# Accumulating gathers for V, and a reordered prologue, in a recommendation kernel on one core

### Which function is being tuned?

```python
e = jnp.stack([tbl_0[ids[:, 0]], ..., tbl_25[ids[:, 25]]], axis=1)   # 1024 x 26 x 32, float32
x1 = einsum('bik,bjk,hij->bhk', e, e, W1) + b1[None, :, None]        # 128 outputs
x2 = einsum('bik,bjk,hij->bhk', x1, e, W2) + b2[None, :, None]
z = concatenate([x1, x2], axis=1).sum(axis=-1)
h = concatenate([z, dense_ctx], axis=1)                              # dense_ctx: 1024 x 16
h = maximum(h @ W_top1 + b_top1, 0.0)                                # 272 -> 512
h = maximum(h @ W_top2 + b_top2, 0.0)                                # 512 -> 256
y = h @ W_top3                                                       # 256 -> 1
```

### What was edited?

U's rows are added into V by the transfers themselves: two rounds of three indirect transfers with `compute_op=ALU.add`, the second after the first has landed, eight of tile 1's gathers between them. VectorE only scales V and copies three columns' rows. V's first terms follow right behind U on TensorE, and cover all 128 partitions. The input `small` is split in two, and the part with `w1a`, `w1b`, `mult`, `minus` and `numbers` is loaded ahead of the tables. The one-hot ring has 9 places; VectorE makes nine one-hots, turns tile 0's first fields, forms the products of their group and then makes the other 31. The split of the dense input comes after V. ScalarE's queue issues the first write of each stage of U. TensorE does 14 products of zeros ahead of the first product of w1f. The loads of `dense` and `top1d` come ahead of that of `top`, and each table is loaded in two parts.

```diff
@@ -50,9 +50,10 @@
 TURNS = ((0, PICK0), (PICK1, 23), (23, F))
 SLICES = 8
 PICK_ROWS = 125
-RING = 7
-BEFORE_V = 3
-V_AFTER = ((0, 1), (2, 3), (4, 5), (6, 7), (8,))
+TABLE_PARTS = ((0, 112), (112, PICK_ROWS))
+RING = 9
+BEFORE_V, BETWEEN_V = 5, 13
+WARM = 14
 
 TOP3_AT = 3
 TILES = B // P
...
@@ -294,7 +295,15 @@
         PRE = len(USTAGES) * len(UQ) + len(VSTEPS)
 
         UPARTS = [[(r // F, max(r, r0), min(r + F, r1)) for r in range(r0 // F * F, r1, F)] for _, r0, r1 in USTAGES]
+        VPARTS = ((0, 0, JN[0]), (1, 0, 10), (1, 10, JN[1]))
         WRITES = [sum(len(UPARTS[s]) for s in range(b, len(USTAGES), 4)) for b in range(4)]
+
+        def u_part(s, n):
+            g, r0, _ = USTAGES[s]
+            p, a, b = UPARTS[s][n]
+            row, j = (g * HALF + p) * HALF, a - p * F
+            dst = udram[row:row + HALF, j * H:(j + b - a) * H].rearrange("q (j h) -> j q h", h=H)
+            return dst, stage[s % 4][a - r0:b - r0, :].rearrange("j (q h) -> j q h", h=H)
 
         @block.sync
         def _(sp):
...
@@ -303,32 +312,32 @@
             for g in range(2):
                 cols = slice(g * HALF * H, (g + 1) * HALF * H)
                 sp.dma_start(w2[:, cols], io["w2"][:, cols]).then_inc(w2_loaded[g], 16)
+            sp.dma_start(first_all[:], io["first"]).then_inc(first_loaded, 16)
             for i in range(n_pick):
-                sp.dma_start(table[:, i * SLICES:(i + 1) * SLICES, :],
-                             tables[PICK0 + i].rearrange("(p s) k -> p s k", s=SLICES)).then_inc(table_loaded, 16)
+                for p0, p1 in TABLE_PARTS:
+                    sp.dma_start(table[p0:p1, i * SLICES:(i + 1) * SLICES, :],
+                                 tables[PICK0 + i].rearrange("(p s) k -> p s k", s=SLICES)[p0:p1]
+                                 ).then_inc(table_loaded, 16)
             sp.dma_start(idx1[:], io["idx1"]).then_inc(idx_loaded[1], 16)
+            sp.dma_start(vidx[:], io["vidx"]).then_inc(vidx_loaded, 16)
+
+            sp.wait_ge(zeroed, 1)
+            sp.dma_start(udram[UROWS:UROWS + 1, :].rearrange("o (j h) -> (o j) h", h=H), zero[0:F, :]
+                         ).then_inc(uzero_written, 16)
             sp.dma_start(small_all[:], io["small"]).then_inc(small_loaded, 16)
-            sp.dma_start(vidx[:], io["vidx"]).then_inc(vidx_loaded, 16)
-
-            sp.wait_ge(zeroed, 1)
-            sp.dma_start(udram[UROWS:UROWS + 1, :].rearrange("o (j h) -> (o j) h", h=H), zero[:]
-                         ).then_inc(uzero_written, 16)
-
-            for s, (g, r0, _) in enumerate(USTAGES):
+
+            for s in range(len(USTAGES)):
 
                 sp.wait_ge(pre_free, len(UQ) * (s + 1))
-                for p, a, b in UPARTS[s]:
-                    row, j = (g * HALF + p) * HALF, a - p * F
-                    dst = udram[row:row + HALF, j * H:(j + b - a) * H].rearrange("q (j h) -> j q h", h=H)
-                    src = stage[s % 4][a - r0:b - r0, :].rearrange("j (q h) -> j q h", h=H)
-                    sp.dma_start(dst, src).then_inc(u_written[s % 4], 16)
-
-            sp.wait_ge(hot_ready, n_pick * SLICES)
-            sp.dma_start(top_all, io["top"]).then_inc(top_loaded, 16)
+                for n in range(1, len(UPARTS[s])):
+                    sp.dma_start(*u_part(s, n)).then_inc(u_written[s % 4], 16)
 
             sp.wait_ge(pre_free, PRE)
             for x, name in zip(dense, ("dense", "top1d")):
                 sp.dma_start(x, io[name]).then_inc(dense_loaded, 16)
+
+            sp.wait_ge(hot_ready, n_pick * SLICES)
+            sp.dma_start(top_all, io["top"]).then_inc(top_loaded, 16)
 
             for n in range(TILES):
 
...
@@ -367,14 +376,21 @@
             pool.wait_ge(uzero_written, 16)
             for b in range(4):
                 pool.wait_ge(u_written[b], 16 * WRITES[b])
-            for c in range(2):
-                for t in range(2):
+            pool.wait_ge(pre_free, PRE)
+
+            def add_to_v(t):
+                for c, j0, j1 in VPARTS:
                     nc.gpsimd.indirect_dma_start(
-                        out=other[c][t], out_offset=None, in_=udram,
+                        out=V[:, (V0[c] + j0) * H:(V0[c] + j1) * H], out_offset=None, in_=udram,
                         in_offset=bass.IndirectOffsetOnAxis(ap=vidx[:, 2 * c + t:2 * c + t + 1], axis=0),
-                        element_offset=J0[c] * H,
-                    ).then_inc(v_gathered[c][t], 16)
-            gather(1, positions[BEFORE_V:])
+                        element_offset=(J0[c] + j0) * H, compute_op=ALU.add,
+                    ).then_inc(v_added[t], 16)
+
+            add_to_v(0)
+            gather(1, positions[BEFORE_V:BETWEEN_V])
+            pool.wait_ge(v_added[0], 16 * len(VPARTS))
+            add_to_v(1)
+            gather(1, positions[BETWEEN_V:])
             for n in range(2, TILES):
 
                 pool.wait_ge(turned[-1], n - 1)
...
@@ -403,7 +419,10 @@
                 last = nc.vector.memset(prod[n][:, :, ONE_ROW:ONE_ROW + 1], 1.0)
             last.then_inc(preset, 1)
 
-            dve.wait_ge(table_loaded, 16 * n_pick)
+            dve.wait_ge(first_loaded, 16)
+            nc.vector.tensor_tensor(small["w1a"], small["w1a"], small["w1b"], ALU.add).then_inc(w1r_ready, 1)
+
+            dve.wait_ge(table_loaded, 16 * n_pick * len(TABLE_PARTS))
             for k in range(3):
                 last = nc.vector.tensor_copy(parts[:, :, k, :], table)
                 last.then_inc(table_step, 1)
...
@@ -456,8 +462,8 @@
                 if s:
                     dve.wait_ge(turned[1], n + 1)
                     dve.wait_ge(turned[2], n + 1)
-                if n == 0:
-                    dve.wait_ge(pick_ready, n_pick if s else 3)
+                if s and n == 0:
+                    dve.wait_ge(pick_ready, n_pick)
                 nc.vector.tensor_copy(
                     near[s][:, 0:2 * U_HALF * HALF].rearrange("p (u f) -> p u f", f=HALF),
                     emb[:, n * 2 * U_HALF:(n + 1) * 2 * U_HALF, s * HALF:(s + 1) * HALF]).then_inc(near_ready[s], 1)
...
@@ -527,40 +533,42 @@
                             dve.wait_ge(split_step, 3 * n + 2)
                 last.then_inc(dense_ready, 1)
 
-            for i in range(n_pick):
-                make_hot(i)
+            make_hots(0, RING)
             turn(0, 0)
             bring_near(0, 0)
+            for h in range(2):
+                products(0, 0, h)
+            make_hots(RING, n_pick * SLICES)
             turn(0, 1)
             turn(0, 2)
             bring_near(0, 1)
             for h in range(2):
-                for g in range(4):
+                for g in range(1, 4):
                     products(0, g, h)
 
-            split_dense()
-
-            dve.wait_ge(pre_free, PRE)
-            step = 0
+            dve.wait_ge(small_loaded, 16)
+            nc.vector.tensor_tensor(small["z1a"], small["z1a"], small["z1b"], ALU.add).then_inc(zw_ready, 1)
+            dve.wait_ge(zw_ready, 1)
+            for c in range(2):
+                half = small["z1a"][:, c * H:(c + 1) * H]
+                nc.vector.tensor_scalar(half, half, small["zmult"][:, c:c + 1], None, ALU.mult)
+            nc.vector.tensor_tensor(small["xa"], small["xa"], small["xb"], ALU.add).then_inc(zw_ready, 1)
+            dve.wait_ge(zw_ready, 2)
+            nc.vector.tensor_tensor(small["z1a"][:, H:], small["z1a"][:, H:], small["xa"][:, H:], ALU.add)
+            nc.vector.tensor_scalar(cin_bk[:], small["cin_b"], float(K), None, ALU.mult).then_inc(zw_ready, 1)
+
+            dve.wait_ge(v_added[1], 16 * len(VPARTS))
             for c in range(2):
                 n = RN[c]
-                v = V[0:n, V0[c] * H:(V0[c] + JN[c]) * H]
+                v3 = V[0:n, V0[c] * H:(V0[c] + JN[c]) * H].rearrange("r (j h) -> r j h", h=H)
                 m = small["mult"][0:n, V0[c]:V0[c] + JN[c]].unsqueeze(2).to_broadcast([n, JN[c], H])
-                v3 = v.rearrange("r (j h) -> r j h", h=H)
-                for t in range(2):
-                    dve.wait_ge(v_gathered[c][t], 16)
-                    nc.vector.tensor_tensor(v, v, other[c][t][0:n, :], ALU.add).then_inc(v_step, 1)
-                    dve.wait_ge(v_step, step + t + 1)
-                last = nc.vector.tensor_tensor(v3, v3, m, ALU.mult)
-                if c == 0:
-                    last.then_inc(v_ready, 1)
-                    step += 2
-                    continue
-                last.then_inc(v_step, 1)
-                dve.wait_ge(v_step, step + 3)
-
-                lower, upper = (v3[:, f:f + 2 * len(PAIRED) - 1:2, :] for f in PAIRED[0])
-                nc.vector.tensor_copy(upper[0:n - LOW], lower[LOW:n]).then_inc(v_ready, 1)
+                nc.vector.tensor_tensor(v3, v3, m, ALU.mult).then_inc(v_step if c else v_ready, 1)
+            dve.wait_ge(v_step, 1)
+
+            lower, upper = (v3[:, f:f + 2 * len(PAIRED) - 1:2, :] for f in PAIRED[0])
+            nc.vector.tensor_copy(upper[0:n - LOW], lower[LOW:n]).then_inc(v_ready, 1)
+
```

(94 more changed lines are left out.)

### What did one profiled run look like?

How to read it: one execution, slowest core, us unless ns; L and a number is a source line. 1 busy time by engine, 2 the same in 40 slices (tenths; PEclk the granted TensorE clock), 3 DMA queues, 4 the chain that set the end, 5 groups by cost and what they waited for, 6 DMA issues and landing times.

```text
span 292.7 us, 6400 instructions
## 1 busy us (share of the span) xinstructions
PE 264.5 (90%) x2450; PEld 240.1 (82%) x2450; DVE 157.9 (54%) x611; ACT 159.9 (55%) x496; POOL 178.3 (61%) x176
## 2 busy tenths in 40 slices
PE   0999999299259999999999999999999999999996
PEld 0444766299259999999999999999999999999995
DVE  7039967949999958326902962294249307800000
ACT  3263443856104857286657647673857276656603
POOL 4778716778897777777777777777777760000000
PEclk9999999779887999999999999999999999999999
DMA  7997765980100001100200020011001100100010
GB/s 234 259 290 205 203 164 190 388 333 9 29 6 17 13 14 24 29 15 16 37 16 12 15 37 17 15 20 33 15 12 29 25 17 0 27 0 2 0 26 1
DMA packets 20425, 20.45 MB, mean 70 GB/s; under 512 B 3889, under 2 KB 18848, under 8 KB 19627
## 3 DMA queue, kind: packets, MB, share of 16 engines
q1 hardware_dynamic: 14277, 11.35, 14.1%
q0 software_dynamic: 5952, 7.35, 9.3%
q10 hardware_dynamic: 166, 1.35, 1.4%
HBM read 14.81 MB, written 5.22 MB: 68 GB/s over the span
## 4 chain that ended last, share of the span: by engine, by line
PE 72%; DMA 9%; ACT 8%; DVE 6%; SPq 2%; issue 2%; DVEq 0%; ACTq 0%
PE tps L783 35%; PE z_bank L802 19%; DMA w<-in_top1d 5%; PE tps L832 4%; DVE V L552 3%; ACT mov L601 3%; PE tps L755 3%; PE tps L731 3%; ACT late L645 3%; DMA w<-in_w 2%; DMA udram<-scratch 2%; PE near L745 2%; PE z_bank L745 2%; SPq L324 2%; PE m_bank L850 1%
## 5 line engine op out<-in xcount | busy, mean ns | idle before, releaser
L355 POOL DMA_INDIRECT rows<-in_tbl,idx x168 | 174.0, 1036 | 53.5 <-issue 50.9
L783 PE MATMUL tps<-mov,prod 128*127 128x112 f32 (+1 forms) x1024 | 119.1, 278 | 6.7 <-DVE prod L482 6.0
L783 PEld LDWEIGHTS tps<-mov,prod 128*127 128x127 f32 (+1 forms) x1024 | 116.4, 194 | 10.2 <-issue 8.1
L621 ACT COPY T<-tps 127x272 f32<-127x272 f32 (+1 forms) x128 | 46.1, 365 | 39.6 <-PE tps L783 33.9
L802 PE MATMUL z_bank<-T,V 127*128 127x128 f32 (+1 forms) x464 | 56.7, 285 | 8.9 <-DVE V L554 5.6
L802 PEld LDWEIGHTS z_bank<-T,V 127*128 127x128 f32 (+1 forms) x464 | 55.4, 200 | 9.2 <-issue 9.2
L601 ACT COPY mov<-emb 32x208 f32<-32x208 f32 x128 | 47.6, 372 | 15.7 <-DVE emb L449 14.3
L490 DVE TENSOR_TENSOR prod<-near,emb 128x32 f32<-128x32 f32 (+4 forms) x320 | 39.8, 194 | 0.0
L482 DVE TENSOR_TENSOR prod<-near,emb 128x640 f32<-128x640 f32 (+4 forms) x80 | 38.3, 516 | 0.0
L497 DVE TENSOR_TENSOR prod<-near,emb 128x208 f32<-128x208 f32 (+1 forms) x64 | 16.8, 263 | 37.5 <-PE tps L783 37.1
L449 DVE STREAM_TRANSPOSE emb<-rows 128x448 f32<-128x448 f32 (+2 forms) x24 | 13.5, 603 | 36.0 <-DMA rows<-in_tbl,idx 36.0
(11 more groups left out here) (59 smaller groups left out, 171.9 us busy)
## 6 DMA issues: line engine op xcount, KB each, us to landing
udram<-scratch SPq DMA_DIRECT2D x22, 169.0 KB
rows<-in_tbl,idx POOLq DMA_INDIRECT x168, 2.3
w<-in_w SPq DMA_DIRECT2D x2, 832.0 KB, 6.8
late<-pids_dram ACTq DMA_DIRECT2D x1, 1280.0 KB, 10.5
late<-in_top SPq DMA_DIRECT2D x1, 1028.0 KB, 11.6
small<-in_small SPq DMA_DIRECT2D x1, 793.5 KB, 12.8
cross<-T SPq DMA_DIRECT2D x8, 84.5 KB
T<-in_tbl SPq DMA_DIRECT2D x5, 125.0 KB
```

The source lines that it names most:

```text
L355: nc.gpsimd.indirect_dma_start(out=rows[par][:, f * K:(f + 1) * K], out_offset=None, in_=tables[f], in_offset=bass.IndirectOffsetOnAxis(ap ...
L621: last = nc.scalar.copy(dst[:, :, :, u0:u0 + EVAC], src)
L783: last = nc.tensor.matmul(tps[bk][0:RN[c], v * w:(v + 1) * w], prod[h][:, u, R0[c]:R0[c] + RN[c]], mov[h][:, u, :, :], start=True, stop=True)
```

### How fast was the old version?

| | |
|---|---|
| time, median of 3 runs | 293.91 us |
| the profiled execution's own time | 294.55 us |
| its span in the trace | 292.7 us |
| TensorE matmul busy | 264.5 us, 90% |
| VectorE busy | 157.9 us, 54% |
| ScalarE busy | 159.9 us, 55% |
| GpSimd busy | 178.3 us, 61% |
| waits: GpSimd for the writes of U | 7.1 us |
| waits: TensorE's z for V on VectorE | 5.6 and 3.3 us |

### What happened to the run time?

Run time went up by 2.1%.

The changed kernel took 300.42 us, the median of 4 runs (298.06 to 301.92), against 294.04 us (293.65 to 294.34) for the kernel before: a ratio of 1.021 (1.013 to 1.029). Faster was forecast, 285.2 us; it is slower by 2.1%. The profiled execution took 299.01 us, with a span of 296.8 us, 4.1 us more than before; the trace therefore accounts for 4.5 of the 6.4 us by which the medians differ, and what set apart the two executions near 301.9 us was not profiled.

What follows compares the result with a forecast made beforehand. TensorE was taken to bound steady state, VectorE's chain the first 98 us; V at 73.5, split to 80, products to 88.2 put the second T at 89.5, 8.7 us sooner: 285.2 us, 8 in 10 between 281.5 and 290.0.

Steps and rivals of the forecast that it cites:

- the landing of the second round: V's second round of adding transfers, behind eight gathers: estimated to land at 65 to 70 us, 68 used.
- The start: GpSimd's first addition into V: estimated from 43 us, where U's rows started at 44.86 before.
- The length: V's two rounds from 43 us: first landed at 53 to 57, second at 65 to 70; a round at most some 10.
- The rest of the sum: After landing at 68: V ready 73.5, split ends 80, half a tile's products 88.2, second T about 89.5.
- the last leg: Half a tile's products end at 88.2; with 1 us allowed, second T starts about 89.5 in place of 98.21.
- The way that came true: Adding so slow the second round lands after 80 us, second T past 100, time 296 us; slower given 0.06.
- The split behind V: Dense input's split, 6.35 us, moves behind V on VectorE: first z no longer waits for it, tile 1's products do.

### Why was the prediction wrong?

**The main cause.** Letting the transfers add U's rows into V made V's data come later than VectorE could have added them itself. With that one part taken back, four plain gathers at once and VectorE adding, and all else of the change kept, the kernel took 285.98 us in place of 300.42, and beat the 294.61 of the kernel before. In the changed kernel VectorE stood still for 25.4 us until the last row landed at 81.8 and finished V at 87.2; with plain gathers it did not wait for them, began its additions at 56.7 and finished V at 72.2. The change saved VectorE 10.0 us of additions and made it begin 25.1 us later: 15 us net for V. The second T moved by 12.8 us and the time by 14.4. A second cause, the long run of one-hots that held GpSimd up, was worth 7.8 us by itself (below); with either one taken back the kernel was under the time of the kernel before, by 2.9% and by 0.7%.

**The step that failed: the landing of the second round.** The forecast had both additions' data at 68 us; they landed at 81.8, 13.8 us later. It went wrong in two terms.

- *The start, 6.3 us.* GpSimd was taken to issue the first addition at 43; it did at 49.3. U's writes were not what held it: one of the gathers queued ahead lasted 10.39 us instead of 0.94, until VectorE's 31 one-hots in an unbroken run were over (46.41; the gather ended at 46.53). With the same operations on VectorE, product operations set between the one-hots, no gather beside them and ahead of the additions took over 1.1 us, the first addition left at 41.3, and the kernel took 292.6 us, 7.8 us less. When fewer gathers stood ahead, the first addition itself lasted 10.41 us. Before, no run had more than 15 one-hots, and GpSimd was idle from 37.7 to 44.9, waiting for U's writes; the new order put a run of 31 where tile 1's gathers now stand. The prediction had no such term in that stretch, though it allowed for slow descriptors elsewhere. The Trainium skill (SBUF — State Buffer, "Who interferes with whom") has operations like these `tensor_scalar` ones able to contend with GpSimd for a shared port that the first to issue holds for its whole instruction, and "A bandwidth-pool intuition that's wrong (but worth ruling out)" has the blocked side go on some 115 ns after VectorE's end. The 0.12 us between 46.41 and 46.53 agree; that the block lasts over many instructions in a row is what these traces add. They show the hold and what ends it, and not the port itself.
- *The length, 7.5 us.* From first issue to last landing 25 us were allowed, 32.5 were needed. At a full DMA share the adding transfers moved 205 GB/s in the first round (172 to 221 in the second) and plain gathers of the same rows 412 to 414. Plain rounds in the same places took 9.4 to 10.4 us from issue to landing, the second adding round 16.7.

The hold could have been read, in small, from the kernel before. VectorE made 15 one-hots in a row there, from 27.11 to 33.33, and a gather of GpSimd's reads:

```profile
31.38 2.07 POOL L355 DMA_INDIRECT rows<-in_tbl,idx  x1 [0.30 <-issue]
```

It is the third gather begun inside that run, 2.07 us long, and it ends at 33.45, 0.12 us after the run.

**Why the rate alone is not the answer.** With plain transfers left in two rounds, and VectorE adding, the kernel took 298.8 us, 1.7 us less than with the adding ones. The second round was still issued only at 65.8, behind eight gathers, its DMA engines idle before it, and VectorE's additions came back on top. Plain transfers don't need rounds, since each lands in a buffer of its own, and sent all at once they bring the 14 us; the adding ones go to the same bytes of V, and the program has the second round wait for the first. So the accumulating gathers cost this kernel their half rate and their order together. How much plain rounds would bring with no gathers between them was not tried.

**The rest of the sum held, the last leg in part by luck.** From the landing on, the lengths were right: scaling and copy 5.4 us (5.5 forecast), the split 6.5 (6.35), products of half a tile 8.3 (8.29). The second T came at 102.3, which is 12.8 us past the forecast of 89.5: the 13.8 us of the late landing, less about 1 us that had been allowed for small operations. But the products were not alone in front of it. A second path, of almost the same length, ended last: ScalarE copies tile 1's transposed rows (94.7 to 97.8), only then takes tile 0's z, and tile 0's dense layers follow on TensorE. The forecast had no such path. With plain gathers at once it shows: V came 1.3 us before its forecast of 73.5 and half a tile's products ended at 87.0, but the second T started only at 89.5, because the dense layers ran at a granted clock of 0.50 after 4.0 us without products (the first took 3.79 us in place of 2.05). That this kernel then took 285.98 us, so near the 285.2 forecast, owes something to these two errors cancelling. Every later tile followed at 27.4 us, as before, and the span of the changed kernel grew by exactly the delay of its second T, 4.1 us.

**The way that came true.** The strongest way to a slower kernel was named with its condition and price: adding so slow that the second round lands past 80 us, 296 us. It landed at 81.8, the second T came at 102.3, past the 100 that went with it, and the time was 300.4 us. The price was 4.4 us too low, and the condition was met only with the held gather's help: with the one-hots broken up and the adding transfers kept, the last row landed at 73.4 and the kernel took 292.6 us, so slow adding by itself did not reach it. That way got a chance of only 6%, because the range of the landing was set from plain copies with a few microseconds added, and no row of the kernel before showed an adding transfer at all.

**The split behind V** was forecast to delay tile 1's products, and did. With the split put back ahead of V the kernel took 298.07 us, a few microseconds less at most and not clear of the runs' spread: what then ended last was z, which waits for the same late V and, after 16 us without products, started at a granted clock of 0.50.

### What carries over to other kernels?

Work moved off an engine into a transfer is paid in arrival time: compare when the data must be there with when it will be, and treat the rate of a kind of transfer that no row shows as unknown, not as that of a plain copy. Where the program makes one round of additions wait for the other, as here, the overlap is lost as well. And an order that gives VectorE one long run of one-source 16-bit operations should be read against GpSimd's queue in the same stretch: breaking the run, with no work removed, was worth 7.8 us here.

### What did the runs show of the hardware that was not expected?

- Indirect gathers from DRAM that add into SBUF moved 205 GB/s at a DMA share of 1.00, plain ones of the same rows 412 to 414. GpSimd's issue of one took 1.53 to 1.57 us in the changed kernel, that of a plain one in its place 0.94.
- GpSimd's issue of an indirect transfer can be held for 8.4 to 10.4 us by a run of VectorE operations of 0.4 us each; a held gather ended 0.11 to 0.13 us after the run in four traces, a held adding transfer 1.45 us after it. Where GpSimd was at its gathers when the run began, one or two inside it got through in 1.25 to 1.28 us each; where it first issued 3.4 us into the run, that first issue was held. Why the hold begins where it does stays open.
- After 15.9 us without products TensorE took up z at a granted clock of 0.50, the lower of its two levels, 1.2 GHz: 58 products took 9.56 us, against 6.65 us where V came without a wait. In the changed kernel this cost nothing, since ScalarE was at tile 1's copies until 97.8 and z was complete at 95.3.
